# Feed-forward layers with features on the partitions, scores moved behind an output step, and the state update as two matmuls

**Trace summary.** The page is one execution under the profiler, slowest core; times in us unless marked ns, Lnnn a source line. Parts: engine busy times, 40 slices in busy tenths (PEclk is TensorE's granted clock), DMA queues, the critical chain, the costliest instruction groups (busy, mean ns, idle before and its releaser), DMA issues.

```text
span 1955.2 us, 33861 instructions
## 1 busy us (share of the span) xinstructions
PE 1783.1 (91%) x11888; PEld 1591.4 (81%) x11888; DVE 1178.2 (60%) x2476; ACT 843.7 (43%) x2294; POOL 611.6 (31%) x768
## 2 busy tenths in 40 slices
PE   5998999899899999998969979998988999999989
PEld 4997777788888888887849967777888888888878
DVE  5555888554456566666455558885554556666664
ACT  4234445323344444445533344453233444444465
POOL 1012444001255555551010124440002555555510
PEclk9999999999999999998969999999999999999989
DMA  2120000002322222220021200000023222222200
GB/s 81 47 105 17 17 17 24 11 1 74 89 90 90 90 90 90 90 92 10 12 80 40 105 17 18 17 24 11 1 74 90 90 90 90 90 91 94 90 6 17
DMA packets 49783, 110.83 MB, mean 57 GB/s; under 512 B 5712, under 2 KB 14544, under 8 KB 49104
## 3 DMA queue, kind: packets, MB, share of 16 engines
q1 hardware_dynamic: 49616, 108.66, 16.8%
HBM read 106.02 MB, written 2.62 MB: 56 GB/s over the span
## 4 chain that ended last, share of the span: by engine, by line
PE 63%; DVE 9%; issue 8%; DMA 7%; ACT 6%; POOL 4%; SPq 2%; DVEq 0%; POOLq 0%; ACTq 0%
PE ps L491 23%; PE ps L563 11%; DMA w_raw<-in_w_in 6%; PE ps L532 5%; PE ps L768 4%; PE ps L787 4%; PE ps L555 3%; PE ps L778 2%; POOL rb L417 2%; PE ps L663 2%; PE ps L644 2%; PE ps L519 2%; PE ps L664 2%; PE ps L792 2%; SPq L372 2%
## 5 line engine op out<-in xcount | busy, mean ns | idle before, releaser
L468 POOL TENSOR_TENSOR y<-yg,sz 128x128 f32<-128x128 f32 x256 | 209.8, 820 | 262.2 <-DVE yg L1539 262.2
L563 PE MATMUL ps<-w_out,yT 128*128 128x256 f32 x1024 | 226.1, 379 | 0.0
L1527 DVE SCALAR_TENSOR_TENSOR ssm_state<-ssm_state,pdec,ps 64x64 f32<-64x64 f32 x448 | 125.2, 279 | 165.7 <-PE ps L778 159.1
L563 PEld LDWEIGHTS ps<-w_out,yT 128*128 128x128 f32 x1024 | 192.5, 190 | 24.9
L417 POOL TENSOR_TENSOR rb<-ra,rb 128x512 f32<-128x512 f32 x80 | 118.6, 1482 | 221.9 <-DVE rb L1367 221.8
L787 PE MATMUL ps<-xz_x,mt 128*128 128x128 f32 x1024 | 167.5, 282 | 2.6 <-DVE mt L1515 1.4
L1499 DVE TENSOR_TENSOR_SCAN lmat<-dec,ident 128x512 f32<-128x512 f32 x128 | 155.9, 1218 | 0.4 <-issue 0.4
L491 PE MATMUL ps<-w_in_hi,xnT_hi 128*128 128x256 f32 x512 | 155.5, 304 | 0.0
L1539 DVE TENSOR_TENSOR yg<-ps,xd 128x128 f32<-128x128 f32 x256 | 74.6, 291 | 128.7 <-issue 88.8
L854 ACT ACTIVATE silu_g<-ps 128x352 f32<-128x352 f32 x112 | 51.7, 465 | 228.6 <-PE ps L491 228.5
L491 PE MATMUL ps<-gu_hi,xnT_hi 128*128 128x352 f32 x448 | 148.9, 332 | 0.0
(11 more groups left out here) (170 smaller groups left out, 4809.1 us busy)
## 6 DMA issues: line engine op xcount, KB each, us to landing
dec<-dec_dram SPq DMA_DIRECT2D x64, 512.0 KB, 5.1
w_raw<-in_w_in SPq DMA_DIRECT2D x32, 512.0 KB, 4.3
pdec<-dec_dram SPq DMA_DIRECT2D x128, 128.0 KB, 2.9
w_raw<-in_gu SPq DMA_DIRECT2D x14, 704.0 KB, 4.2
w_raw<-in_w_qkv SPq DMA_DIRECT2D x8, 768.0 KB, 4.9
dn_raw<-in_dn SPq DMA_DIRECT2D x14, 384.0 KB, 4.8
w_out<-in_w_o SPq DMA_DIRECT2D x2, 2048.0 KB, 11.9
w_out<-in_w_out SPq DMA_DIRECT2D x2, 2048.0 KB, 8.5
```

Of the source, the lines that this page charges most:

```text
L468: nc.gpsimd.tensor_tensor(y[:, c, bass.ds((2 * i + w) * P, P)], yg[:, s], sz[:, s], ALU.mult).then_inc(s_out.sem, 1)
L563: mm = nc.tensor.matmul(ps[:, 4 + s, 0:DM], yT[:, s, t, :], w_out[:, t, :], start=(t == 0), stop=(t == NT - 1))
L1527: ins = nc.vector.scalar_tensor_tensor(ssm_state[q, nxt, q], ssm_state[q, cur, q], pdec[q, (c + 1) * P - 1:(c + 1) * P], ps[q, 7, q], ALU. ...
```

**Starting point.**

| what | us |
|---|---|
| time of the profiled execution / its span | 1956.97 / 1955.2 |
| TensorE busy in the span, all stages | 1783.1 (91%) |
| stretch 40 to 180, feed-forward 0 of the first batch: length, TensorE busy, granted clock | 140.0, 134.37, 1.00 |
| stretch 440 to 520, feed-forward 1 of the first batch: length, TensorE busy, granted clock | 80.0, 71.09, 0.90 |
| stretch 520 to 910, SSM of the first batch: length, TensorE busy, granted clock | 390.0, 359.72, 0.98 |
| ScalarE, SiLU of 128x352 from PSUM in feed-forward 0, one | 0.466 |
| ScalarE, copy of 128x512, one | 0.631 |
| GpSimd, subtraction of 128x512 (`w_qkv_lo`) in the stretch 40 to 180, one | 1.293 |
| VectorE, product of 128x512 from PSUM with a table, one | 0.691 |
| VectorE, `dn_lo`, 128x768 from two SBUF operands, in the stretch 40 to 180, one | 3.388 |

**Reference program.**

```python
# layer 0, feed-forward: 8 experts of 176 features, the best 2 for each token, and a shared one of 352
scores = softmax(xn @ gate_weight.T); combine = scores where among the top 2, else 0
act = silu(gate part of xn @ Wgu[e].T) * (up part)
y = sum over e of (act[e] * combine[:, e]) @ Wd[e].T  +  (silu(xn @ Sg.T) * (xn @ Su.T)) @ Sd.T
# layer 1, feed-forward, 704 features, weights quantised to integers: W = (wq - 128) * scale[row]
y = qlinear(silu(qlinear(xn, gate)) * qlinear(xn, up), down)
# layer 1, SSM, for each head of 64 x 64
states = states * dec + x_t (outer) b_t ;  y_t = states @ c_t + x_t * D
```

**Change tried.** Feed-forward 0 is cut into 14 tiles of 128 features (three for the shared expert, eleven for the eight experts) and feed-forward 1 into 6, the last one half full. The weights are now the stationary operand of the gate and up matmuls and 512 tokens the moving one, so the hidden values arrive with features on the partitions and serve as the down matmul's stationary operand without transposes. The down results of all tiles accumulate in four PSUM banks. The combining weights are transposed, written to memory and loaded again broadcast over partitions, and GpSimd multiplies them in; GpSimd also makes the low parts of feed-forward 0's weights, VectorE those of feed-forward 1. The scales of feed-forward 1 are given to the activations as per-partition values. In the SSM stage the scores come behind the third chunk's outputs, and the state update of a pair of heads is two matmuls of 64 columns, one for each head, instead of one of 128 columns.

```diff
+SHARED = 2 * FE
+NF0 = 14
+EXPERT_TILES = NE * FE // P
+F0 = tuple(range(EXPERT_TILES, NF0)) + tuple(range(EXPERT_TILES))
+SHARED_TILES = NF0 - EXPERT_TILES
+HID = 704
+NF1 = 6
+NF = NF0 + NF1
+FW = KT * 2 * P + DM
...
+        fw_raw = fixed("fw_raw", [P, 2, FW])
+        s_dn = fixed("s_dn", [P, DM])
+        s_gu = fixed("s_gu", [P, NF1, 2])
...
+            def ffn_weights(b, k, src):
+                n = b * NF + k
+                sp.wait_ge(f_wgl.sem, f_wgl.done(n - 2))
+                sp.wait_ge(f_wdl.sem, f_wdl.done(n - 2))
+                sp.dma_start(fw_raw[:, k % 2, :], src).then_inc(fw_in[k % 2], 16)
...
+                for k in range(NF0):
+                    ffn_weights(b, k, a["fw0"][F0[k]])
+                    if k == SHARED_TILES:
+                        sp.wait_ge(rt_combcopy.sem, rt_combcopy.done(b))
+                        sp.dma_start(comb_dram, comb_T[:]).then_inc(comb_out, 16)
+                        sp.wait_ge(comb_out, 16 * (b + 1))
+                    if k >= SHARED_TILES:
+                        e = k - SHARED_TILES
+                        sp.wait_ge(f_comb.sem, f_comb.done(2 * (b * EXPERT_TILES + e - 2) + 1))
+                        for x, (row, p0, p1) in enumerate(expert_rows(F0[k])):
+                            sp.dma_start(comb[p0:p1, e % 2, :], comb_dram[row:row + 1, :].broadcast_to([p1 - p0, T])).then_inc(comb_in[e % 2], 16)
...
+                for k in range(2):
+                    ffn_weights(b, NF0 + k, a["fw1"][k].bitcast(F32))
...
+                def weights_lo(k, part):
+                    n = b * NF + k
+                    cols, hi, lo = ((slice(0, KT * 2 * P), f_wgh, f_wgl), (slice(KT * 2 * P, FW), f_wdh, f_wdl))[part]
+                    pool.wait_ge(hi.sem, hi.done(n))
+                    nc.gpsimd.tensor_tensor(fw[k % 2][1][:, cols], fw_raw[:, k % 2, cols], fw[k % 2][0][:, cols], ALU.subtract).then_inc(lo.sem, 1)
...
+                landed = [0, 0]
+                for k in range(NF0):
+                    e = k - SHARED_TILES
+                    if e >= 0:
+                        landed[e % 2] += len(expert_rows(F0[k]))
+                        pool.wait_ge(comb_in[e % 2], 16 * (b * COMB_LOADS[e % 2] + landed[e % 2]))
+                    for hf in range(2):
+                        u = 2 * (b * NF + k) + hf
+                        if e >= 0:
+                            pool.wait_ge(f_silu.sem, f_silu.done(u))
+                            nc.gpsimd.tensor_tensor(silu_g[:, hf, :], silu_g[:, hf, :], comb[:, e % 2, hf * HALF:(hf + 1) * HALF], ALU.mult).then_inc(f_comb.sem, 1)
+                        if k + 1 < NF0:
+                            weights_lo(k + 1, hf)
...
-            def gate_up(b, g, c, weights, split):
-                n = (b * GRP + g) * NC + c
-                if c == 0:
-                    pe.wait_ge(w_hi.sem, w_hi.done(split))
-                    pe.wait_ge(w_split.sem, w_split.done(split))
-                pe.wait_ge(f_hid.sem, f_hid.done(n - 2))
-                for j in range(2):
-                    mm = three_passes(ps[:, 2 * (c % 2) + j, 0:FG],
-                                      lambda l, k: xnT[l][:, k, c * P:(c + 1) * P],
-                                      lambda r, k: weights[r][:, k, j * FG:(j + 1) * FG])
+            def gate_up(b, k, hf, together=False):
+                n = b * NF + k
+                u = 2 * n + hf
+                if hf == 0:
+                    pe.wait_ge(f_wgh.sem, f_wgh.done(n))
+                    pe.wait_ge(f_wgl.sem, f_wgl.done(n))
+                pe.wait_ge(f_hid.sem, f_hid.done(u - 2))
+                for j in range(1 if together else 2):
+                    mm = three_passes(ps[:, 2 * hf + j, :],
+                                      lambda l, kk: fw[k % 2][l][:, (2 * kk + j) * P:(2 * kk + j + 1) * P],
+                                      lambda r, kk: xnT[r][:, kk, hf * HALF:(hf + 1) * HALF])
                 mm.then_inc(f_gu.sem, 1)
 
-            def hid_turn(b, g, c):
-                n = (b * GRP + g) * NC + c
...
+            def down(b, k, hf, first, last, rows=P):
+                n = b * NF + k
+                u = 2 * n + hf
+                if hf == 0:
+                    pe.wait_ge(f_wdh.sem, f_wdh.done(n))
+                    pe.wait_ge(f_wdl.sem, f_wdl.done(n))
+                pe.wait_ge(f_hi.sem, f_hi.done(u))
+                pe.wait_ge(f_lo.sem, f_lo.done(u))
+                for j in range(4):
+                    c = 4 * hf + j
+                    for x, (l, r) in enumerate(SPLITS):
+                        mm = nc.tensor.matmul(ps[:, 4 + c // 2, (c % 2) * DM:(c % 2 + 1) * DM], hidT[l][0:rows, hf, j * P:(j + 1) * P],
+                                              fw[k % 2][r][0:rows, KT * 2 * P:FW], start=(first and x == 0 and c % 2 == 0),
+                                              stop=(last and x == 2), skip_group_check=True)
                 mm.then_inc(f_dn.sem, 1)
-            def ffn_group(b, g, slot, weights, split, last=False):
-                for c in range(NC):
-                    if c + 2 < NC or not last:
-                        g2, c2 = following(g, c, 2)
-                        gate_up(b, g2, c2, weights[c + 2 >= NC], split + (c + 2 >= NC))
-                    if c + 1 < NC or not last:
-                        hid_turn(b, *following(g, c, 1))
-                    down(b, g, c, slot)
...
+                for u in range(2 * NF0):
+                    if u == 2:
+                        pe.wait_ge(own_dve, 2 * b + 2)
+                        pe.wait_ge(f_hid.sem, f_hid.done(2 * b * NF + 2))
+                        for c in range(NC):
+                            mm = nc.tensor.matmul(ps[0:NE, c // 4, c % 4 * P:(c % 4 + 1) * P], combine[:, c, :], ident4[:, 0:P],
+                                                  start=True, stop=True)
+                        mm.then_inc(rt_combT.sem, 1)
+                        down(b, 1, 0, False, False)
+                        pe.wait_ge(rt_combcopy.sem, rt_combcopy.done(b))
+                        gate_up(b, 2, 0)
+                        continue
+                    if u + 2 < 2 * NF0:
+                        gate_up(b, (u + 2) // 2, u % 2)
+                    down(b, u // 2, u % 2, u < 2, u >= 2 * NF0 - 2)
                 end_phase(pe, b, 1)
...
-                gate_up(b, G0, 0, gu1, split_ffn1(b, 0))
-                gate_up(b, G0, 1, gu1, split_ffn1(b, 0))
+                gate_up(b, NF0, 0)
                 pe.wait_ge(s_dec.sem, s_dec.done(b))
-                hid_turn(b, G0, 0)
-                for k in range(G1):
-                    ffn_group(b, G0 + k, k, (gu1, gu[1])[k:], split_ffn1(b, k), last=(k == G1 - 1))
+                gate_up(b, NF0, 1)
+                for u in range(2 * NF1):
+                    k = (u + 2) // 2
+                    if u + 2 < 2 * NF1:
+                        gate_up(b, NF0 + k, u % 2, together=(k == NF1 - 1))
+                    down(b, NF0 + u // 2, u % 2, u < 2, u >= 2 * NF1 - 2, rows=(64 if u >= 2 * NF1 - 2 else P))
                 end_phase(pe, b, 4)
...
-                    nc.tensor.matmul(ps[:, 7, 0:P], b_tok[:, c, :], xw[:, c % 2, :], start=True, stop=True).then_inc(s_up.sem, 1)
+                    for h in range(2):
+                        q = slice(64 * h, 64 * h + 64)
+                        mm = nc.tensor.matmul(ps[q, 7, 0:64], b_tok[:, c, q], xw[:, c % 2, q], start=True, stop=True)
+                    mm.then_inc(s_up.sem, 1)
...
-                        if ahead and j == 2:
-                            unit_scores(u + 1, nhf)
                         ssm_update(u, m, c)
                         ssm_outputs(u, m, c)
                         if ahead and j == 0:
@@ -812,6 +815,8 @@
                             project_b(u + 1, nw, nhf)
                         if ahead and j == 1:
                             project_c(u + 1, nw, nhf)
+                        if ahead and j == 2:
+                            unit_scores(u + 1, nhf)
...
+            def silu(b, k, hf, scale=1.0, rows=P):
+                u = 2 * (b * NF + k) + hf
+                act.wait_ge(f_gu.sem, f_gu.done(u))
+                act.wait_ge(f_hid.sem, f_hid.done(u - 2))
+                nc.scalar.activation(silu_g[0:rows, hf, :], ps[0:rows, 2 * hf, :], ACT.Silu, scale=scale).then_inc(f_silu.sem, 1)
+            def hidden_hi(b, k, hf, scale=1.0, rows=P):
+                u = 2 * (b * NF + k) + hf
+                act.wait_ge(f_hid.sem, f_hid.done(u))
+                act.wait_ge(f_dn.sem, f_dn.done(u - 2))
+                nc.scalar.activation(hidT[0][0:rows, hf, :], hid[0:rows, hf, :], ACT.Copy, scale=scale).then_inc(f_hi.sem, 1)
+            def weights_hi(b, k, part, raw, bias=0.0):
+                n = b * NF + k
+                act.wait_ge(fw_in[k % 2], 16 * (n // 2 + 1))
+                if part == 0:
+                    act.wait_ge(f_gu.sem, f_gu.done(2 * (n - 2) + 1))
```

(153 more changed lines are left out.)

252 lines of the change are left out of this document (49 added, 203 removed).

**After the run.** The edit saved 2.8% of the run time.

The changed kernel takes 1901.31 us (median of 4 runs, 1899.3 to 1904.17) against 1957.76 us for the kernel before, measured again beside it. The ratio is 0.9716 with a 95% interval of 0.9694 to 0.9737: 56 us less. The profiled execution took 1899.3 us, its span is 1897.5 us.

A forecast was written before the change was run, and what follows sets the result against it. TensorE was taken to bound both feed-forward stages before. Savings of 2 x 7 (feed-forward 0), 2 x 16 (feed-forward 1) and 28 (scores), less 10 (split update), made 64 us, hence 1895 us; range 1860 to 1935 us.

The forecast's parts named there:

- feed-forward 0: First feed-forward stage: expert half tiles at about 4.7 us, slightly above TensorE's pace; 7 us saved per batch.
- feed-forward 1: Second feed-forward stage: 80 us before, 64 us expected, with dequantising off the path; 16 us saved per batch.
- the moved scores: SSM stage: update and outputs of 0.99 us go ahead and fit in most of 28 waits; about 28 us saved.
- the split update: SSM state update: two 64-column matmuls issued 448 times, charged 0.02 us, a loss of 10 us in all.
- The strongest way to the other side: Feed-forward: GpSimd and VectorE slow each other, expert half tile 6.5 us, 79 us added, 1974 us; chance of slower 0.10.

**Why the prediction was right, and where its terms were off.**

The forecast was 1895 us, with 1860 to 1935 us as the range; 1901.31 us was measured. The direction and the main mechanism were right, but the closeness of the sum is partly luck, because terms that were too large and too small nearly cancelled. Between the two traces, 57.7 us apart, feed-forward 0 gave 17.7 us (14 predicted), feed-forward 1 23.2 us (32), the moved scores about 40 us (28), the split update cost 17.4 us (10), the SSM stages lost 9.2 us more, and the rest of the kernel gave 3.2 us, the last two not in the sum.

**The main cause** is work and idle time taken from TensorE in the two feed-forward stages. With the feed-forward part of the change alone, the SSM stage left as before, the kernel took 0.9813 of the time before, 37 of the 56 us (28 to 45 us by the interval). In feed-forward 0 the trace before has forty chunks of 1.960 us gate and up, 0.246 us transposes and 1.151 us down, 134 us; after, 28 half tiles (128 features by 512 tokens) of about 4.25 us make 119 us. Of these 15 us, 9.8 are the transposes (40 x 0.246), 5.8 the down matmuls (40 x 1.151 against 28 x 1.436), and gate and up cost the same. About half of the 5.8 us is padding, since a group's 352 features were padded to 384, which made 360 down matmuls and not 336; the other half is the first down matmul behind the transposes, which was followed after 0.20 us and not 0.12 us. When four transposes of a constant were put back into each half tile, the kernel became 27 us slower, so this work lies on the path.

**Feed-forward 0: the pace was mis-sized, and so were the ends.** The prediction gave an expert half tile 4.7 us, because a chain of SiLU, GpSimd's multiplication, VectorE's product and ScalarE's copies would be slower than TensorE. By these figures the stage would take 129 us and not 133 us, 4 us less; the 7 us that it kept for each batch are not worked out. The chain is not slower: half tiles repeat every 4.24 to 4.27 us, and without the combining weights still every 4.24 us. What the prediction then left out is the price of the combining weights at the ends of the stage. With them left out altogether feed-forward 0 took 128.7 us and not 140.7 us in the first batch, 5.6 us less at the start and 6.2 us at the end. At its start, the timeline of TensorE in the changed kernel:

```profile
43.86 1.91 PE L597 MATMUL ps<-ident,combine 128*8 128x128 f32 x16
48.21 0.36 PE L533 MATMUL ps<-fw_hi,hidT_hi 128*128 128x256 f32 x1 [2.44 <-DVE hidT_lo L1206]
...
49.92 0.63 PE L497 MATMUL ps<-xnT_hi,fw_hi 128*128 128x512 f32 x1
50.35 0.63 PE L497 MATMUL ps<-xnT_lo,fw_hi 128*128 128x512 f32 x1
```

Transposing the combining weights takes 1.91 us, a wait of 2.44 us follows, and behind the wait the 512-column matmuls run 0.43 us apart and not 0.23 us: the granted clock was 0.50 from 49.4 to 52.8 us. At its end, the timeline of ScalarE:

```profile
145.77 0.40 ACT L876 ACTIVATE fw_hi<-fw_raw 128x256 fp32r<-128x256 f32 x1
149.85 1.67 ACT L843 ACTIVATE w_qkv_hi<-w_raw 128x512 fp32r<-128x512 f32 x3 [3.68 <-DMA w_raw<-in_w_qkv]
151.43 0.57 ACT L859 ACTIVATE silu_g<-ps 128x512 f32<-128x512 f32 x1
```

and TensorE's timeline beside it:

```profile
155.67 0.55 PE L533 MATMUL ps<-fw_hi,hidT_hi 128*128 128x256 f32 x1 [3.65 <-DVE hidT_lo L1206]
```

The loads of the combining weights wait in SyncE's program for GpSimd (50.0 us in nine waits of the first batch), and the attention weights come behind them there: they were issued at 137.79 us, after the last of those loads at 135.98 us, and at 125.15 us in the kernel without combining weights. ScalarE stands 3.68 us before the copy of those weights, the last tile's SiLU is behind that copy, and TensorE waits 3.65 us. The granted clock fell to 0.50 during this wait, at 155.2 us, and TensorE's next matmuls ran at the lower level. In the kernel without combining weights the same copy followed with no wait. In all the prediction had 14 us saved in both batches, and 17.7 us were.

**Feed-forward 1: the baseline was too long.** The prediction set 64 us after against 80 us before. The 80 us were a stretch of the table that holds 7 us of the next stage; from matmul to matmul the stage took 72.6 and 72.3 us, and takes 59.8 and 61.9 us now. The saving is 23.2 us and not 32. TensorE's work fell from 16 x 3.36 = 54 us to 10 x 4.24 + 2 x 2.84 = 48 us for each batch; the other half is time around the work. The prediction put that down to dequantising, group changes and the clock. The timeline of TensorE in the kernel before shows two long waits in the first batch's stage:

```profile
465.47 0.55 PE L519 MATMUL ps<-ident,hid 128*128 128x128 f32 x3 [2.77 <-DVE hid L1212]
498.11 0.90 PE L519 MATMUL ps<-ident,hid 128*128 128x128 f32 x3 [4.03 <-DVE hid L1212]
```

The first is dequantising: VectorE was busy with `gu_f`, `dn_f` and `dn_lo` from 457.80 to 464.98 us, apart from 1.31 us, before it came to the product. The second is not, as ScalarE's timeline shows:

```profile
496.09 1.06 ACT L838 ACTIVATE w_in_hi<-w_raw 128x1024 fp32r<-128x1024 f32 x1 [7.80 <-issue]
497.05 0.45 ACT L854 ACTIVATE silu_g<-ps 128x352 f32<-128x352 f32 x1
```

ScalarE stood 7.80 us before the copy of the SSM stage's first weights, with the SiLU for TensorE behind it. The profile names no releaser; the program lets the copy wait for the load of these weights, and SyncE issued that load at 492.31 us. In the changed kernel this copy starts at 481.17 us without a wait. So the prediction had one of two causes.

**Scores: the mechanism was right, the size was taken from the wrong end.** Before the scores TensorE waits for a copy of ScalarE that they read. The prediction took the gain from the work that moved ahead of this wait, 0.99 us each time and 28 us in all, and not from the wait. With one update matmul in both kernels, moving the scores shortened the two SSM stages from 802.7 to 762.5 us, 40.2 us, of which 33.3 us is idle time of TensorE and 6.9 us its busy time; in the trace before the wait was 43.8 us. The same edit taken back in the changed kernel cost 32 us of its time. The timeline of ScalarE in the kernel before tells why there was a wait:

```profile
617.94 1.06 ACT L838 ACTIVATE w_in_hi<-w_raw 128x1024 fp32r<-128x1024 f32 x1 [3.60 <-DMA w_raw<-in_w_in]
...
620.09 0.63 ACT L1114 ACTIVATE cT<-ps 128x512 f32<-128x512 f32 x1
```

ScalarE stands before the next head's weights until they land, and the copies for TensorE queue behind. In that kernel the scores began 2.83 us after this weight copy began; with the scores moved and one update matmul, 3.66 us after it, while the copy they need was over 0.88 us earlier. So the wait is not shifted but covered. ScalarE's 14 waits for the weights between 500 and 860 us also fell, from 55.4 us in the kernel before to 41.9 us, which goes with more coming back than the moved work; why the weights land earlier against the rest was not tried.

**The split update: mis-sized, 17 us and not 10.** The prediction charged 0.02 us, 448 times, for two matmuls of half the columns in place of one. There are 224 updates; the trace lists each float32 matmul as two passes, which makes 448. With one update matmul put back alone the kernel took 0.9615 of the time before, not 0.9716, and the SSM stages 17.4 us less. Where no wait comes between, an update with its first output step costs 0.237 us more (medians, from start to start). That would be 53 us, but with the shorter update TensorE waits for others more often: its listed waits for VectorE's sum behind the outputs are 7.9 us with one update matmul and 1.6 us with two. The means over all updates, waits counted and up to the first matmul behind the outputs, are 1.165 us with one matmul and 1.249 us with two, 0.084 us more, and 224 x 0.084 = 19 us. The passes of the 64-column tiles are not what costs: four of them, in two pairs 0.107 us apart, take no longer than two of the full tile, 0.110 us apart. The cost lies at the changes of the tile's shape on both sides. When the update was made of two matmuls on the full stationary tile instead, with 64 moving columns each, the kernel took 0.9722 of the time before, as in the change, but for another reason: a pass took 0.112 us with 64 moving columns as with 128, and there were two more of them. The Trainium skill says in TensorEngine Tiling (Array Packing), Key Properties, that a change of the tiling mode drains TensorE; the longer steps on both sides of the 64-column tile agree with it, 0.209 against 0.118 us before and 0.548 against 0.447 us behind. In TensorE: Matmul & The Clock Gate, LDWEIGHTS, it says that a weight load's time goes with the columns of the stationary tile; the update's weight loads took 0.134 us with 64 columns and 0.19 us with 128, which goes that way, though not in proportion.

**Not in the prediction:** with the feed-forward part alone the SSM stages took 9.2 us more than before, with the same instructions. TensorE's busy time in them grew by 8.8 us, and the granted clock was at its lower level for 47.9 us and not 27.0 us; 21 us more at half the rate are worth up to 10 us, so the clock is enough to explain the loss. Why it fell more often was not tried, and each kernel has one trace.

The strongest way to the other side, GpSimd and VectorE slowing each other to 6.5 us for an expert half tile, did not occur: VectorE's 128x512 subtraction from SBUF took 0.69 us in the middle of the stage, also where a subtraction on GpSimd overlapped it. The effect itself is in the record, at one place: the last such subtraction of the first batch's stage took 1.64 us, beside GpSimd's `w_qkv_lo`. In the kernel before, the subtraction that makes the low part of the down weights, `dn_lo`, took 0.96 us once without a GpSimd subtraction beside it, and 3.37 to 3.43 us four times with one.

**What to carry to other kernels.**

When an engine paces a stage, count what a new layout takes from that engine (here transposes and padding), and then look at the two ends of the stage, where a new data path shows its latency: here they gave back 12 us for each batch. A wait for an in-order engine can be covered by work that is ready, but look at what that engine itself stands before; here it was a load, in three places. A matmul cut to half its columns is not half a matmul: price it by passes and by changes of the tile's shape, and test each part of a change alone, since a gain of 56 us here held a loss of 17 us.

**What was not expected of the hardware.**

- Two float32 matmuls of 128x64 between 128x128 ones took 0.237 us more than one of 128x128, and two with a full stationary tile 0.224 us more, by different ways: all of it around the passes in the one, two more passes of 0.112 us in the other.
- The granted clock fell to its lower level in the middle of a kernel whose TensorE is busy nearly throughout: at 49.4 us, 1.2 us after a wait of 2.44 us, and at 486.3 us, 0.2 us after a wait of 1.17 us. In both stretches 512-column matmuls were 0.43 us apart, where they otherwise follow every 0.23 us.
